# Set-up inside the main blocks, inverse sums inside attention, half a step of lead, and another order in the first token stage

**Profiler page.** The page is one execution under the profiler, slowest core; times in us unless marked ns, Lnnn a source line. Parts: engine busy times, 40 slices in busy tenths (PEclk is TensorE's granted clock), DMA queues, the critical chain, the costliest instruction groups (busy, mean ns, idle before and its releaser), DMA issues. The chain is left out here.

```text
span 3009.3 us, 61197 instructions
## 1 busy us (share of the span) xinstructions
PE 2676.8 (89%) x22404; PEld 1370.0 (46%) x22404; DVE 2116.7 (70%) x6687; ACT 1700.1 (56%) x2375; POOL 477.9 (16%) x1074
## 2 busy tenths in 40 slices
PE   5874887785999769999999999999999999999588
PEld 4762555564898612333333333333333333333178
DVE  4444777673665378888888888888888888884056
ACT  4661444443566403666666666666666666667433
POOL 3551111112555300000000000000000000000043
PEclk9996889897999857999999999999999999999889
DMA  5658888876674442112202211220221122000284
GB/s 192 207 190 184 184 178 189 192 158 168 218 233 159 162 93 55 34 26 59 55 6 59 59 34 27 59 55 5 59 59 32 29 59 55 6 17 9 63 255 148
DMA packets 282661, 303.11 MB, mean 101 GB/s; under 512 B 124332, under 2 KB 236240, under 8 KB 282328
## 3 DMA queue, kind: packets, MB, share of 16 engines
q1 hardware_dynamic: 282360, 299.19, 39.0%
HBM read 193.16 MB, written 105.66 MB: 99 GB/s over the span
## 5 line engine op out<-in xcount | busy, mean ns | idle before, releaser
L972 ACT ACTIVATE causal_probs<-causal_s_bank 128x1024 f32<-128x1024 f32 (+3 forms) x1280 | 1089.9, 894 | 498.0 <-PE causal_s_bank L898 342.6
L1018 DVE TENSOR_REDUCE causal_part<-causal_m_bank 128x1 f32<-128x512 f32 x1536 | 1012.5, 686 | 182.4 <-PE causal_m_bank L943 172.1
L943 PE MATMUL causal_m_bank<-causal_KA,causal_QA 96*128 96x512 bf16 (+3 forms) x2560 | 815.2, 364 | 53.9 <-DMA causal_KA<-k_parts 34.2
L898 PE MATMUL causal_s_bank<-causal_QA,causal_KA 99*128 99x512 bf16 (+3 forms) x2560 | 709.1, 348 | 5.9 <-ACT causal_probs L972 4.9
L925 PE MATMUL causal_o_bank<-causal_probs,causal_V 128*17 128x512 f32 (+3 forms) x5120 | 592.7, 535 | 0.4 <-ACT causal_probs L972 0.4
L1015 DVE CUSTOM_DVE_ANT_0 causal_junk<-causal_m_bank,causal_mask_q 128x128 bf16<-128x128 f32 (+3 forms) x1024 | 484.3, 483 | 93.8 <-PE causal_m_bank L943 93.4
L943 PEld LDWEIGHTS causal_m_bank<-causal_KA,causal_QA 96*128 96x128 bf16 x2560 | 211.1, 97 | 743.7 <-DVE causal_part L1018 343.5
L1007 DVE CUSTOM_DVE_ANT_0 window_junk<-window_m_bank,window_mask_q 128x192 bf16<-128x192 f32 x1024 | 295.3, 353 | 128.0 <-PE window_m_bank L940 123.6
L898 PEld LDWEIGHTS causal_s_bank<-causal_QA,causal_KA 99*128 99x128 bf16 x2560 | 242.5, 98 | 217.7 <-ACT causal_probs L972 39.9
L1040 POOL TENSOR_SCALAR causal_neg<-causal_top 128x16 f32<-128x16 f32 x64 | 16.2, 253 | 1607.7 <-DVE causal_top L1025 1607.7
L972 ACT ACTIVATE window_probs<-window_s_bank 128x1024 f32<-128x1024 f32 x128 | 130.6, 1023 | 165.8 <-PE window_s_bank L893 165.8
(11 more groups left out here) (152 smaller groups left out, 2789.5 us busy)
## 6 DMA issues: line engine op xcount, KB each, us to landing
window_QA<-q_parts SPq DMA_DIRECT2D x96, 256.0 KB, 5.2
window_KA<-k_parts SPq DMA_DIRECT2D x96, 256.0 KB, 5.5
causal_QA<-q_parts SPq DMA_DIRECT2D x96, 256.0 KB, 5.2
causal_KA<-k_parts SPq DMA_DIRECT2D x96, 256.0 KB, 5.4
window_V<-values SPq DMA_DIRECT2D x32, 544.0 KB, 7.9
q_parts<-first_parts SPq DMA_DIRECT2D x32, 384.0 KB, 2.8
k_parts<-first_parts SPq DMA_DIRECT2D x32, 384.0 KB, 3.7
q_parts<-middle_parts SPq DMA_DIRECT2D x32, 384.0 KB, 2.8
```

The lines of the kernel that those rows point to most:

```text
L898: last = pe.matmul(bank[:, off:GW], KA[0:ROWS + PARTS, buf, j, PAD + kb * P:PAD + (kb + 1) * P], QA[0:ROWS + PARTS, buf, j, PAD + g * GW + ...
L943: last = pe.matmul(bank[:, 0:n], q_tile(t), KA[0:ROWS, buf, j, PAD + c * GW:PAD + c * GW + n], start=True, stop=True)
L972: act.activation(probs[:, n_pv % 2, 2 * half:2 * half + 2, off:GW], s_bank[:, n_half % 2, :, off:GW], ACT.Exp, scale=score_scale).then_inc ...
L1018: ins = dve.tensor_reduce(part[:, j, t, c:c + 1], bank[:, 0:n], AX, ALU.max)
```

**Starting point.**

| | before |
|---|---|
| median of 3 runs | 3005.4 us (3001.3 to 3019.23) |
| profiled execution's own time | 3011.07 us |
| its span in the trace | 3009.3 us |
| TensorE matmul busy | 2676.8 us (89%) |
| VectorE busy | 2116.7 us (70%) |
| ScalarE busy | 1700.1 us (56%) |
| GpSimd busy | 477.9 us (16%) |
| mean granted TensorE clock | 0.937 |

**Computes.**

```python
x = x + windowed_attention(layernorm(x), w_qkv, w_proj, b_proj)    # keys within 32 tokens either way, scale 16**-0.5
x = x + (layernorm(x) @ CB.T) * (SCB / 127.0) + bias
x = x + causal_attention(layernorm(x), Wq, Wk, Wv, Wo)             # cosine positions added to q and k, scale 256**-0.5
x = x + (layernorm(x) @ CB.T) * (SCB / 127.0) + bias
```

**Modification.** The set-up blocks and the barriers behind them go. Their work stands at the head of the main blocks, behind semaphores of its own. The rows of ones in KA are written by memsets of VectorE (buffers 0 and 1) and GpSimd (buffer 2), not by transfers. Loads of step 1 and of the first values are issued at once. The inverse sums of steps 0 to 14 are made in the attention stage; those of the last step at the head of the next token stage. In the causal stage the scores of a step start LEAD = 20 units after its maxima, not 40. The low maxima are fetched one unit after their store, not after the next store. The token stages have `qkv` in two halves, and the first token stage another order.

```diff
 def token_phase(...)
...
-        with nc.Block() as block:
-            @block.vector
-            def _(dve):
-                n = 1
-                dve.memset(power[:], -0.5).then_inc(power_set, 1)
...
-                        dve.reciprocal(piece(inv, i), piece(at, i)).then_inc(inverted, 1)
...
-        m.barrier_and_clear()
+        LAST_HEADS = slice((STEPS - 1) * HG, STEPS * HG)
...
             def _(sp):
...
+                    if g == 0 and w_proj is not None:
+                        sp.dma_start(last_sums[:, 0], last_heads(attn["sums"])).then_inc(sums_in, 16)
+                    if g == 0 and pos:
+                        sp.wait_ge(pos_zero, 2)
+                        sp.dma_start(pos_full[0:2 * D], con["pos_t"]).then_inc(pos_in, 16)
+                        sp.dma_start(spread_full[0:2 * D], con["spread"]).then_inc(pos_in, 16)
+                if w_proj is not None:
+                    sp.wait_ge(inverted, 1)
+                    sp.dma_start(last_heads(attn["inv"]), last_sums[:, 1]).then_inc(inv_out, 16)
...
             def _(dve):
...
+                if w_proj is not None:
+                    dve.wait_ge(sums_in, 16)
+                    dve.reciprocal(last_sums[:, 1], last_sums[:, 0]).then_inc(inverted, 1)
...
-                for stage, g in slots(["project", "stat_f", "turn_f", "ffn", "turn_q", "qkv", "stat_q"]):
+                for stage, g in slots(["project", "stat_f", "turn_f", "ffn", "turn_q", "qkv_0", "qkv_1", "stat_q"] if w_proj is not None else
+                                      ["qkv_0", "turn_q", "qkv_1", "stat_q"]):
...
             def _(act):
-                for stage, g in slots(["turn_f", "norm_q", "turn_q", "qkv", "norm_f"]):
+                for stage, g in slots(["turn_f", "norm_q", "turn_q", "qkv_0", "qkv_1", "norm_f"] if w_proj is not None else
+                                      ["qkv_0", "turn_q", "qkv_1", "norm_q"]):
...
             def _(pe):
-                for stage, g in slots(["project", "turn_f", "ffn", "turn_q", "qkv"]):
+                for stage, g in slots(["project", "turn_f", "ffn", "turn_q", "qkv_0", "qkv_1"] if w_proj is not None else
+                                      ["qkv_0", "turn_q", "qkv_1"]):
...
 def attention_phase(...)
...
+    LEAD = U if windows else U // 2
+    INVERT_AT = (2, 0) if windows else (1, U // 2)
...
-            return [(n, n // U - 1, n % U) for n in range((STEPS + 1) * U + 2)]
+            return [(n, (n - LEAD) // U, (n - LEAD) % U) for n in range(STEPS * U + LEAD + 2)]
...
-            todo = [(k + 1, "job", i) for i in jobs_at[u]] if k + 1 < STEPS else []
+            todo = [(n // U, "job", i) for i in jobs_at[n % U]] if n < STEPS * U else []
...
                 load(sp, 0, 0, qk_in[0])
                 sp.wait_ge(qk_in[0], 16 * ROW_LOADS)
+                load(sp, 1, 1, qk_in[1])
+                load_v(sp, 0, 0, v_in[0])
...
-                        if n_low:
-                            fetch(n_low - 1)
                         n_low += 1
-                        if n_low == STEPS * QG:
-                            fetch(n_low - 1)
+                    for x, g in turned_in(n - 1):
+                        fetch(x * QG + g)
                     for k, g in copied_in(n):
+                        if k >= 2 and g == 1:
+                            store_inverse(k - 2)
+                        if k and g == 1:
+                            sp.wait_ge(out_done[1], 16 * OUTS * k)
+                            sp.dma_start(step_sums[:, 0], step_heads(scr["sums"], k - 1)).then_inc(sums_in, 16)
...
             def _(dve):
+                dve.memset(part[:], LOWEST).then_inc(part_set, 1)
+                dve.memset(o_bank[:], 0.0).then_inc(o_set, 1)
+                dve.memset(KA[ROWS:ROWS + PARTS, 0, :, PAD:PAD + S], 1.0).then_inc(ones_set[0], 1)
+                dve.memset(KA[ROWS:ROWS + PARTS, 1, :, PAD:PAD + S], 1.0).then_inc(ones_set[1], 1)
+                dve.wait_ge(set_in, 32)
+                dve.tensor_copy(mask_k[...], mask_f).then_inc(mask_set, 1)
...
+                def invert(k):
+                    dve.wait_ge(sums_in, 16 * (k + 1))
+                    if k:
+                        dve.wait_ge(inv_out, 16 * k)
+                    dve.reciprocal(step_sums[:, 1], step_sums[:, 0]).then_inc(inverted, 1)
                 for k in range(STEPS):
                     for u in range(U):
+                        if u == INVERT_AT[1] and k >= INVERT_AT[0] + 1:
+                            invert(k - INVERT_AT[0] - 1)
```

More of the change, by code:

```diff
@@ L208, in token_phase @@
 def token_phase(nc, dram, con, w, scr, tag, src, dst, attn, w_proj, b_proj, has_ffn, w_qkv, pos, windows):
-    lag = {(False, True): dict(stat_q=0, rstd_q=1, norm_q=1, turn_q=2, qkv=3),
+    lag = {(False, True): dict(stat_q=0, rstd_q=1, norm_q=1, turn_q=2, qkv_0=3, qkv_1=3),
            (True, True): dict(scale_a=0, project=1, stat_f=1, rstd_f=1, norm_f=1, turn_f=2, ffn=3, stat_q=3, rstd_q=4,
-                              norm_q=4, turn_q=5, qkv=6),
+                              norm_q=4, turn_q=5, qkv_0=6, qkv_1=6),
            (True, False): dict(scale_a=0, project=1, stat_f=1, rstd_f=1, norm_f=2, turn_f=3, ffn=4),
@@ L215, in token_phase @@
     NGR = B * QG
+    joined = w_proj is not None
     kinds = [k for k in "fq" if f"stat_{k}" in lag]
@@ L237, in token_phase @@
         x_out = [m.sem(f"x_out{i}") for i in range(X_RING)]
-        power_set, stats_done = m.sem("power_set"), m.sem("stats_done")
+        power_set, ones_set, zeros_set, stats_done = (m.sem(n) for n in ("power_set", "ones_set", "zeros_set", "stats_done"))
         mv_done, var_done, minus_done, rstd_done, shift_done, xn_done, turned, upper_done, halves_done = (
@@ L248, in token_phase @@
             at_in = [m.sem(f"at_in{i}") for i in range(A_RING)]
-            sums_in = [m.sem(f"sums_in{b}") for b in range(B)]
-            inverted, inv_out, scaled = m.sem("inverted"), m.sem("inv_out"), m.sem("scaled")
+            last_sums = m.sb("last_sums", [P, 2, HG * S // P])
+            sums_in, inverted, inv_out, scaled = (m.sem(n) for n in ("sums_in", "inverted", "inv_out", "scaled"))
         if w_qkv is not None:
@@ L327, in token_phase, with last_heads @@
-        m.barrier_and_clear()
+        LAST_HEADS = slice((STEPS - 1) * HG, STEPS * HG)
+        def last_heads(x):
+            return x[LAST_HEADS, :].rearrange("h (x c) -> (h x) c", c=HG * S // P)
         def slots(stages):
@@ L379, in _ @@
                         sp.wait_ge(scaled, g + 1)
+                        if g + A_RING == (B - 1) * QG:
+                            sp.wait_ge(inv_out, 16)
                         load_inv(g + A_RING)
@@ L398, in _ @@
                         load_x(g + X_RING)
-                    g = t - lag["qkv"] if w_qkv is not None else -1
+                    g = t - lag["qkv_0"] if w_qkv is not None else -1
                     if 0 <= g < NGR:
@@ L431, in _ @@
                 n_stat = n_qk = 0
-                for stage, g in slots(["project", "stat_f", "turn_f", "ffn", "turn_q", "qkv", "stat_q"]):
+                dve.memset(power[:], -0.5).then_inc(power_set, 1)
+                if windows:
+                    dve.memset(zeros[:], 0.0).then_inc(zeros_set, 1)
+                if w_proj is not None:
+                    dve.wait_ge(sums_in, 16)
+                    dve.reciprocal(last_sums[:, 1], last_sums[:, 0]).then_inc(inverted, 1)
+                if w_qkv is not None:
+                    dve.memset(v_rows[:], 1.0).then_inc(ones_set, 1)
+                for stage, g in slots(["project", "stat_f", "turn_f", "ffn", "turn_q", "qkv_0", "qkv_1", "stat_q"] if w_proj is not None else
+                                      ["qkv_0", "turn_q", "qkv_1", "stat_q"]):
                     if stage in ("project", "ffn"):
@@ L462, in _ @@
                                               ALU.subtract).then_inc(halves_done[k], 1)
-                    if stage == "qkv":
-                        for i in range(4):
+                    if stage in ("qkv_0", "qkv_1"):
+                        for i in range(2):
                             dve.wait_ge(hi_done, n_qk + 1)
+                            if pos and not n_qk:
+                                dve.wait_ge(pos_set, 2)
                             if n_qk >= RING:
@@ L475, in _ @@
                 n_qk = 0
-                for stage, g in slots(["rstd_q", "scale_a", "rstd_f", "qkv"]):
+                if pos:
+                    pool.memset(pos_full, 0.0).then_inc(pos_zero, 1)
+                    pool.memset(spread_full[:], 0.0).then_inc(pos_zero, 1)
+                pool.wait_ge(power_set, 1)
+                for stage, g in slots(["rstd_q", "scale_a", "rstd_f", "qkv_0", "qkv_1"]):
                     if stage == "scale_a":
@@ L511, in _ @@
                 n_qk = n_v = 0
-                for stage, g in slots(["turn_f", "norm_q", "turn_q", "qkv", "norm_f"]):
+                if pos:
+                    act.wait_ge(pos_in, 32)
```

(70 more changed lines are left out.)

6 lines of the change are left out of this document (5 added, 1 removed).

**After the run.** New time over old: 0.9686, so faster.

The kernel takes 2912.0 us (median of 4, 2905.7 to 2916.7) against 3003.4 us before (median of 4, 2997.9 to 3019.2). The ratio is 0.9686, 95% interval 0.9645 to 0.9727: 3% faster. The profiled executions span 2910.8 and 3009.3 us.

What follows compares the result with a forecast made beforehand. Limits were the first token stage's loop, serial set-up blocks and, in the causal joint part, TensorE (198 of 200 us). 27 + 42 + 30 - 6 = 93 us less gave 2912; it said 2915 us, range 2885 to 2950.

Steps and rivals of the forecast that it cites:

- near 10 us a group over 12 groups: 27 us less: First token stage: a group falls from 12.25 us to near 10 with normalisation last and transposes between qkv halves; 27 us less.
- the fear that denser stores would be waited for: First token stage: made denser, it may wait for its stores; so 2915 us was said instead of 2912.
- Set-up blocks, "42 us": Stretches at the start and between stages: without the serial set-up blocks, 42 us less in all.
- the start: Set-up before the first token stage: 3 us less without its block.
- the window gap: Set-up before the window stage: 8 us less of the 17.5 from last store's issue to first load.
- the causal one: Set-up before the causal stage: 10 us less without its block.
- the last: Set-up before the last token stage, with inverse sums made earlier: 10 us less.
- The middle one: Set-up before the middle token stage, with inverse sums made earlier: 11 us less.
- 46.5 + 36.7 - 52.8 = 30: Causal stage, half a step of lead: lone maxima 46.5 us less, lone scores 36.7 less, joint part 52.8 more; 30 less.
- The 6 us set aside for the fetch of low maxima and the reciprocals: Causal stage: an estimated 6 us lost to the last group's maxima reaching their scores and to the reciprocals.
- The strongest way to end slower: Late low maxima in 16 causal steps, window queue stalled: 7 us a step, 112 us, kernel 3025; slower by over 1% 0.03.
- the 24 left of its term: Causal stage: the 30 us gain from half a lead, less the 6 us set aside.

**Why the prediction was right in sum and wrong in terms.**

It said 2915 us, range 2885 to 2950, and faster by over 1%; 2912.0 was measured, 3% faster. The main cause: engines stood idle in serial set-up between stages and in one loop of the first token stage. The stretches between stages became 42.4 us shorter, the first token stage 38.4 us, and the causal stage 19.9 us by starting scores half a step after their maxima; the window stage became 5.4 us longer and the middle one 3.4 shorter. The traces differ by 98.5 us, the medians by 91.3.

**First token stage, "near 10 us a group over 12 groups: 27 us less": right mechanism, term too small.** It measured 38.4. A group that took 12.25 us takes 9.15, so 3.1 less instead of 2.25, and over 12 groups that is 37. The 9.15 us are TensorE's own time, as it is idle for only 1.4 us of the stage, and the fear that denser stores would be waited for did not come true. Before, it was idle for 30.5 us, all of it ahead of the transposes. The other 9 us are TensorE's clock: the same matmuls kept it busy for 159.5 us before and 150.1 after, as the clock was granted at 0.91 in five of nine stretches of 20 us from 40 to 220 us, and in full from 60 to 160 us after. With the normalisation alone put back at the head of ScalarE's slot the kernel took 2955.3 us; with the transposes alone put back ahead of the queries it took 2988.2 us, the stage 34.4 us longer than before the change. So neither half of the reordering would do: a late normalisation opens the loop from VectorE's statistics through GpSimd and ScalarE back to VectorE, and late transposes give TensorE other work until it is done.

**Set-up blocks, "42 us": the gaps gave 42.4, their whole gave less.** Of the single terms the start (3 predicted, 4.8 measured), the window gap (8, 10.0), the causal one (10, 9.4) and the last (10, 11.1) were near. The middle one was 11 and came to 7.1, since TensorE waited for the position operands, copied by ScalarE, 2.9 us longer than for its first scaled values; with that wait moved later the gap fell to 19.6 us, but the stage grew by 4.6, so the miss cost nothing. What failed is that nothing was set against the gain: with only the set-up and the inverse sums changed, the start and the gaps became 37.5 us shorter, but the span only 30.1. The window stage paid 5.4, of which 3.6 before its first scores. The values of step 0, now loaded ahead of the first low maxima, were most of these 3.6: with that load put back behind them, the first scores came 2.5 us sooner.

**Half a lead, "46.5 + 36.7 - 52.8 = 30": ends right, middle wrong.** The lonely maxima shrank by 45.5 and the lonely scores by 40.0, but the joint part, where maxima and scores run together, grew by 65.6, not 52.8. The failed step is that a joint step would keep its 105.6 us: it took 106.4, over 15.5 steps 12.8 us. The 6 us set aside for the fetch of low maxima and the reciprocals had the wrong cause: scores waited for low maxima once, 1.5 us, and with the causal reciprocals left out the joint part still took 1650.2 us, against 1649.4 with them. What the traces point to is the pairing: the step's long maxima now run beside its light scores, VectorE is busy for 47.9 of 53.2 us in that half, and TensorE waits for its plain reductions 30 times instead of 15. This is argued from the rows and not tried, and 0.3 us a step of longer busy time on TensorE has no cause shown. With a whole step of lead a joint step took 105.9 us, and the kernel 2942.6. That it isn't 105.6 goes with 5.2 us more of waits for VectorE's masked reductions, most likely behind the reciprocals; this too was not tried.

**The strongest way to end slower**, late low maxima and a stalled SyncE queue at 7 us a step, did not occur in the causal stage: of 16 steps one waited 1.5 us. In the window stage the scores' waits for low maxima did grow, from 67.2 to 80.2 us in all, but the stage only by 5.4. The sum lies 3 us from the median by luck, as the errors of its terms had different signs: the first stage gave 11.4 us more than its term, while the window stage took 5.4 back and the causal one gave 4 less than the 24 left of its term.

**What to carry to other kernels.**

A term such as "the loop takes 12.25 us" should be followed from an instruction to its own next occurrence, across all engines: every member that reads the other engines' results belongs in it, and moving one member to the end of its engine's slot helps only if its reader has other work meanwhile. A shift between two pipelined parts keeps the sum of their work but not the pairing, so price the joint part by halves. And where a gap's last wait is removed, look at the stage behind it: here 3.8 us came out of a gap, and the stage behind it took 4.6 us more.

**What the hardware showed beyond that.**

The rows of ones are written by memsets of only three partitions, and they are long. Timeline after, first causal maxima:

```profile
990.72 6.92 POOL L1041 MEMSET causal_KA<- 3x8192 bf16 x1
991.92 6.88 DVE L984 MEMSET causal_KA<- 3x8192 bf16 x1 [1.76 <-issue]
...
1000.46 6.88 DVE L985 MEMSET causal_KA<- 3x8192 bf16 x1 [1.66 <-issue]
...
1006.58 0.48 PE L930 MATMUL causal_m_bank<-causal_KA,causal_QA 96*128 96x128 bf16 x3 [24.83 <-DMA causal_KA<-k_parts]
```

6.88 us for 8192 bf16 elements a partition is 0.84 ns each. On VectorE 2176 float32 elements of v_rows on 128 partitions took 1.87 us, 0.86 ns each, and 1088 float32 elements on 32 partitions 0.96 us, 0.89 ns each. So neither the type nor the number of partitions shows in the rate. The Trainium skill, page "VectorE: DVE Perf Modes", section "Zero memsets can be issued as uint32 (trn2)", says that a memset takes one cycle an element whatever the type; the trace agrees in that the type makes no difference. VectorE's second memset ended at 1007.3, 0.8 us after TensorE had begun the first maxima, which VectorE then has to reduce. So this set-up hid behind the loads but for that 0.8 us.
